# An audio tower on one core: a written-out order for all sixteen turns, and a PSUM bank per job and turn

## The edit

The start list, the recurring list and the end list of each engine are replaced by one list that names every step of all sixteen turns. In TensorE's list each entry also carries the first PSUM bank of its job in that turn; the old table of banks stays for the path for other inputs (turns 16 to 31, not run here). The steps, their instructions and the waits that their data and buffers need are as before; the waits for banks follow from the new order and banks. The diff, with the lists cut to their starts and two stretches of the end of TensorE's:

```diff
-        PRE, POST = 6, 3
         ORDER = {
-            "pe": ("ffn.g_2:6 A.dpre:1 C.c:3 att.nb1:5 att.nb0:5 att.cen:4 ffn.o:6 att.var:4 att.proj:5 B.c:2 "
...
+            "pe": ("prep.qkvp:0/0 prep.w0:0/1 prep.w1:0/0 A.xT:0/2 prep.w2:0/4 B.xT:0/6 A.xT:1/4 B.xT:1/0 "
+                    "B.dpre:0/6 A.dpre:0/2 A.z:0/2 A.c:0/6 A.b:0/2 A.s:0/2 B.z:0/2 B.b:0/6 B.s:0/2 A.dpre:1/4 "
...
+                    "ffn.h1_2:13/4 ffn.h2_1:13/2 att.s0:14/6,0 D.s:15/4 D.c:15/0 ffn.h2_2:13/4 ffn.gT:13/6 "
+                    "att.y0:14/7 ffn.g_0:13/0 att.cen:15/6 ffn.g_1:13/0 att.var:15/7 ffn.g_2:13/2 att.s2:14/0,6 "
...
+                    "att.nrow:15/5 ffn.h2_0:14/0 ffn.h1_2:14/2 att.nb0:15/6 att.nb1:15/4 ffn.h1_1:14/0 "
+                    "att.proj:15/4 ffn.h2_1:14/0 ffn.cen:15/5 ffn.h2_2:14/6 ffn.gT:14/4 ffn.var:15/2 ffn.g_0:14/2 "
+                    "ffn.rh:15/4 ffn.g_1:14/2 ffn.h1_0:15/0 ffn.lg:15/4 ffn.h1_1:15/2 ffn.h2_0:15/0 ffn.g_2:14/4 "
...
+            "act": ("prep.l2:0 B.x:0 A.x:0 prep.l3:0 A.exp:0 B.exp:0 A.ln:0 B.ln:0 A.decay:0 B.decay:0 prep.l5:0 "
...
+            "sp": ("prep.l1:0 prep.l4:0 prep.l0:0 A.load:0 B.load:0 A.load:1 B.load:1 A.load:2 B.swap:0 B.load:2 "
...
-        FIRST = {
-            "pe": ("prep.w0:0 prep.w1:0 A.xT:0 prep.w2:0 A.dpre:0 B.xT:0 A.z:0 A.b:0 A.s:0 prep.qkvp:0 A.c:0 "
...
-            "act": ("A.x:0 A.exp:0 A.ln:0 B.x:0 A.decay:0 prep.l2:0 B.exp:0 B.ln:0 A.x:1 B.decay:0 A.exp:1 A.ln:1 "
...
-            "sp": ("B.load:0 A.load:0 A.swap:0 A.load:1 B.swap:0 B.load:1 A.swap:1 prep.l0:0 A.load:2 B.swap:1 "
...
-        LAST = {
...
-        BANK = dict([
+        SPARE = dict([
...
-        def turns(who):
-
-            lags = entries(ORDER[who])
-            return [(w, i - lag) for i in range(PRE, NG - POST) for w, lag in lags if 0 <= i - lag < NG]
-
-        MAIN = {who: entries(FIRST[who]) + turns(who) + entries(LAST[who], NG) for who in ORDER}
+        MAIN = {who: entries(ORDER[who]) for who in ORDER}
...
+        BANK = {(w, g): b for w, b in SPARE.items() for g in range(NG, 2 * NG)}
+        for entry in ORDER["pe"].split():
+            step_, banks_ = entry.split("/")
+            w_, g_ = step_.split(":")
+            BANK |= {(job, int(g_)): int(b) for job, b in zip(PAIRED.get(w_, (w_,)), banks_.split(","))}
...
-                here = range(BANK[w_], BANK[w_] + JOBS[w_][0])
+                here = range(BANK[w_, g_], BANK[w_, g_] + JOBS[w_][0])
...
-        def out_of(job):
-
-            return ring[:, BANK[job]:BANK[job] + JOBS[job][0]]
+        def out_of(job, g):
+
+            return ring[:, BANK[job, g]:BANK[job, g] + JOBS[job][0]]
```

More of the change, by code:

```diff
@@ L187, in audio_tower @@
         flag_i = sb("flag_i", [1, 1], I32)
-        PRE, POST = 6, 3
         ORDER = {
[20 rows of a table removed]
-        }
-        FIRST = {
[56 rows of a table removed]
-        }
-        LAST = {
[118 rows of a table removed]
-        }
-        BANK = dict([
[317 rows of a table added]
+        }
+        SPARE = dict([
             *((job, 0) for job in "A.dpre ffn.o att.n2 A.z A.s att.s01 A.c C.z ffn.h2_1 att.s30 ffn.h2_2 B.gen C.gen D.gen".split()),
@@ L444, in audio_tower, with entries @@
             IN_ORDER += [(w_.split()[0], f"{u_}.{w_.split()[1]}") for w_ in steps_]
-        def entries(text, end=0):
-            return [(w, int(g) + end) for w, g in (entry.split(":") for entry in text.split())]
-        def turns(who):
-            lags = entries(ORDER[who])
-            return [(w, i - lag) for i in range(PRE, NG - POST) for w, lag in lags if 0 <= i - lag < NG]
-        MAIN = {who: entries(FIRST[who]) + turns(who) + entries(LAST[who], NG) for who in ORDER}
+        def entries(text):
+            return [(w, int(g)) for w, g in (entry.split("/")[0].split(":") for entry in text.split())]
+        MAIN = {who: entries(ORDER[who]) for who in ORDER}
         for who, steps_ in MAIN.items():
             assert len(set(steps_)) == len(steps_)
-        last_ssm = max(i for i, (w, g) in enumerate(MAIN["dve"]) if w[0] in UNITS)
-        MAIN["dve"].insert(last_ssm + 1, ("prep.flags", NG - 1))
-        MAIN["pe"].insert(MAIN["pe"].index(("ffn.h2_2", NG - 1)), ("prep.flag", NG - 1))
-        MAIN["dve"].insert(MAIN["dve"].index(("ffn.hidw2", NG - 1)), ("prep.again", NG - 1))
         JOBS["prep.flag"] = (1, "dve prep.again")
-        BANK["prep.flag"] = BANK["ffn.rh"]
         for k_ in range(LAYERS):
@@ L535, in halves, with qk_made @@
             return ap.rearrange("p (b c) -> p b c", b=2)
-        def qk_made(i):
-            return out_of("att.qk")[:, :, i * COLS // 2:(i + 1) * COLS // 2]
+        def qk_made(i, g):
+            return out_of("att.qk", g)[:, :, i * COLS // 2:(i + 1) * COLS // 2]
         def columns(ap, u):
@@ L765, in ssm @@
                     need(g, *x_read(u), back=1)
-                    a.activation(xs[u][:, 0:2], out_of(f"{u}.xT")[:, :, 0:COLS], ACT.Copy).then_inc(me, 1)
+                    a.activation(xs[u][:, 0:2], out_of(f"{u}.xT", g)[:, :, 0:COLS], ACT.Copy).then_inc(me, 1)
                 if s == "exp":
                     need(g, f"pe {u}.dpre")
-                    o = out_of(f"{u}.dpre")[:, :, 0:WIDE[u]]
+                    o = out_of(f"{u}.dpre", g)[:, :, 0:WIDE[u]]
                     if g < NG:
@@ L801, in norm @@
                     need(g, f"dve {u}.hn", back=1)
-                    a.activation(rstd[w][:], out_of(f"{u}.cen")[:, 0, 0:COLS], ACT.Square).then_inc(me, 1)
+                    a.activation(rstd[w][:], out_of(f"{u}.cen", g)[:, 0, 0:COLS], ACT.Square).then_inc(me, 1)
                 if s == "lnv":
                     need(g, f"pe {u}.var")
-                    a.activation(rstd[w][:], out_of(f"{u}.var")[:, 0, 0:COLS], ACT.Ln, bias=eps_col[:]).then_inc(me, 1)
+                    a.activation(rstd[w][:], out_of(f"{u}.var", g)[:, 0, 0:COLS], ACT.Ln, bias=eps_col[:]).then_inc(me, 1)
                 if s == "rstd":
@@ L815, in attention @@
                     for b in range(2):
-                        ins = a.activation(halves(qk_sq[:, b]), qk_made(b), ACT.Square, bias=bqk_col[:, b:b + 1])
+                        ins = a.activation(halves(qk_sq[:, b]), qk_made(b, g), ACT.Square, bias=bqk_col[:, b:b + 1])
                     ins.then_inc(me, 1)
@@ L827, in attention @@
                         ins = a.activation(v1[KROW:KROW + 1, 2 * b:2 * b + 2, :, 0:HD + 1].rearrange("o q h d -> o (q h) d"),
-                                           out_of("att.vs")[KROW - 32 * b:KROW - 32 * b + 1, 0, 0:4 * H * (HD + 1)].rearrange(
+                                           out_of("att.vs", g)[KROW - 32 * b:KROW - 32 * b + 1, 0, 0:4 * H * (HD + 1)].rearrange(
                                                "o (h d) -> o h d", d=HD + 1), ACT.Copy)
@@ L835, in attention @@
                     a.activation(pm[q % 2][h][0:TOUT].rearrange("m a j n -> m a (j n)"),
-                                 out_of(f"att.s{q}{h}")[0:TOUT, :, 0:COLS], ACT.Square,
+                                 out_of(f"att.s{q}{h}", g)[0:TOUT, :, 0:COLS], ACT.Square,
                                  bias=two_col[0:TOUT], scale=0.5 ** 0.5).then_inc(me, 1)
@@ L841, in attention @@
                     need(g, "pe att.nrow", f"dve att.att{q // 2}", back=1)
-                    a.activation(yT[:, q], out_of(f"att.y{q}")[:, 0, 0:2 * TOUT], ACT.Copy).then_inc(me, 1)
+                    a.activation(yT[:, q], out_of(f"att.y{q}", g)[:, 0, 0:2 * TOUT], ACT.Copy).then_inc(me, 1)
                 if s == "nln":
@@ L845, in attention @@
                     need(g, "pe att.nb0", "pe att.nb1", back=1)
-                    a.activation(y_rec[:], out_of("att.nrow")[:, 0, 0:2 * TOUT], ACT.Ln).then_inc(me, 1)
+                    a.activation(y_rec[:], out_of("att.nrow", g)[:, 0, 0:2 * TOUT], ACT.Ln).then_inc(me, 1)
                 if s == "rec":
@@ L855, in experts @@
                     need(g, "pe ffn.lg", back=1)
-                    a.activation(rh[0:2 * RH, :], out_of("ffn.rh")[0:2 * RH, 0, 0:COLS], ACT.Relu, bias=rb1_col[:]).then_inc(me, 1)
+                    a.activation(rh[0:2 * RH, :], out_of("ffn.rh", g)[0:2 * RH, 0, 0:COLS], ACT.Relu, bias=rb1_col[:]).then_inc(me, 1)
                 if s == "prexp":
@@ L869, in experts @@
                     for h in range(2):
-                        ins = a.activation(hid1[:, h], out_of(f"ffn.h1_{k}")[:, h, 0:COLS], ACT.Relu,
+                        ins = a.activation(hid1[:, h], out_of(f"ffn.h1_{k}", g)[:, h, 0:COLS], ACT.Relu,
                                            bias=b1_col[:, h, k:k + 1])
@@ L876, in experts @@
                     need(g, f"dve ffn.hidw{(k - 1) % NEP}", back=0 if k else 1)
-                    a.activation(hid2[:], out_of(f"ffn.h2_{k}")[:, :, 0:COLS], ACT.Relu, bias=b2_col[:, k:k + 1]).then_inc(me, 1)
+                    a.activation(hid2[:], out_of(f"ffn.h2_{k}", g)[:, :, 0:COLS], ACT.Relu, bias=b2_col[:, k:k + 1]).then_inc(me, 1)
                 if s == "gateT":
@@ L882, in experts @@
```

(32 more changed lines are left out.)

## The program it belongs to

```python
def ssm_layer(x, A_log, Dp, W_dbc, W_dt, b_dt):
    A = -exp(A_log)
    delta, Bm, Cm = split(einsum('ble,ce->blc', x, W_dbc), [1, 1 + 64])
    delta = softplus(einsum('blr,er->ble', delta, W_dt) + b_dt)
    dA, dBx = exp(delta[..., None] * A), (delta * x)[..., None] * Bm[:, :, None, :]
    hs = associative_scan(h' = h * dA + dBx)
    return einsum('blen,bln->ble', hs, Cm) + Dp * x

def attn(x):                       # 8 heads of 8 channels
    qn, kn = normalized q * 8**0.5 * temperature, normalized k * 8**0.25
    y = 0.5 * (qn.kn)**2 @ v1 + 8**0.5 * (qn.kn) @ v1 + 8 * sum(v1)   # v1 = [1, v] / N
    return (y[1:] / y[0]) @ Wproj.T + bproj

def ffn(x):                        # 6 experts, the best 2 of each token
    logits = softmax(relu(x @ router_w1 + b) @ router_w2 + b)
    top_w, top_i = top_k(logits, 2)
    each expert: relu(relu(x @ w1 + b1) @ w2 + b2) @ w3 + b3
    return sum of the two chosen, weighted by softmax(top_w)

h = three ssm layers, pooled by 2 after the first two
h = h + attn(layernorm(h))
h = h + ffn(layernorm(h))
```

## Where the time went without the edit

| what | before |
|---|---|
| time, median of 3 | 780.29 us (777.36 to 786.83) |
| time of the profiled execution | 785.5 us |
| span of the profiled execution | 783.7 us |
| PE busy (matmuls) | 684.3 us, 87% |
| DVE busy | 612.8 us, 78% |
| ACT busy | 523.8 us, 67% |
| POOL busy | 333.3 us, 43% |
| chain that ended last, by engine | PE 64%, DVE 15%, ACT 11%, issue 3%, ACTq 3%, DMA 2%, POOL 1% |
| mean granted clock of TensorE | 0.943 of 2.4 GHz |

### Profiler output for the unedited kernel

One profiled execution on the slowest core, in us unless ns is written; L12 is line 12 of the kernel. 1 busy time (PEld: TensorE's weight loads), 2 busy tenths in 40 slices (PEclk: granted clock), 3 DMA queues, 4 the chain that ended last, 5 costly groups with the idle time before them and its releaser, 6 DMA issues.

```text
span 783.7 us, 18705 instructions
## 1 busy us (share of the span) xinstructions
PE 684.3 (87%) x7686; PEld 318.6 (41%) x7686; DVE 612.8 (78%) x1079; ACT 523.8 (67%) x930; POOL 333.3 (43%) x291
## 2 busy tenths in 40 slices
PE   4576689899999999999999998989999998887974
PEld 2222234344444444444444443434444434333321
DVE  6479989889898989898989898988888885744130
ACT  1153476869787887878787868686877757666331
POOL 6156562646454546464546444271545352211000
PEclk9877899999999999999999999999999999999565
DMA  3223211112021211112020202112101001000001
GB/s 77 51 64 77 60 46 30 26 31 57 19 57 29 47 39 46 41 28 58 23 62 20 66 14 62 41 25 60 47 17 30 2 14 24 6 11 1 11 0 25
DMA packets 79875, 28.31 MB, mean 36 GB/s; under 512 B 71588, under 2 KB 79780, under 8 KB 79780
## 3 DMA queue, kind: packets, MB, share of 16 engines
q1 hardware_dynamic: 71904, 26.08, 14.4%
q10 hardware_dynamic: 7875, 0.94, 0.8%
HBM read 13.28 MB, written 3.05 MB: 21 GB/s over the span
## 4 chain that ended last, share of the span: by engine, by line
PE 64%; DVE 15%; ACT 11%; issue 3%; ACTq 3%; DMA 2%; POOL 1%; SPq 0%; DVEq 0%
PE ring L1004 17%; ACT pm L835 7%; PE ring L1074 6%; PE ring L1061 5%; PE ring L1160 4%; PE ring L1011 3%; PE ring L1015 3%; PE ring L1132 3%; PE ring L1036 3%; PE ring L1141 2%; PE ring L1123 2%; PE ring L977 2%; ACTq L898 2%; PE ring L1029 2%; PE ring L1098 2%
## 5 line engine op out<-in xcount | busy, mean ns | idle before, releaser
L835 ACT ACTIVATE pm<-ring,two_col 93x744 f32<-93x744 f32 x128 | 105.7, 871 | 14.3 <-PE ring L1061 12.7
L1436 DVE TENSOR_TENSOR hidw<-hid,ring 128x744 f32<-128x744 f32 x48 | 44.5, 926 | 33.3 <-PE ring L1123 25.3
L1061 PE MATMUL ring<-q_exp,qk 32*93 32x372 f32 x512 | 58.3, 524 | 12.3 <-ACT pm L835 8.7
L1074 PE MATMUL ring<-pm,v 97*32 97x93 f32 x2048 | 53.8, 251 | 8.8 <-ACT pm L835 7.8
L691 POOL TENSOR_TENSOR h_in<-base_D,carry_D 128x372 f32<-128x372 f32 x16 | 17.0, 1060 | 100.6 <-DVE base_D L1322 100.6
L687 POOL TENSOR_TENSOR du_A<-delta_A,x_A 128x744 f32<-128x744 f32 x16 | 38.2, 2385 | 47.7 <-ACT delta_A L783 32.5
L870 ACT ACTIVATE hid<-ring,b_col 128x372 f32<-128x372 f32 x96 | 49.0, 562 | 7.1 <-PE ring L1141 7.1
L1074 PEld LDWEIGHTS ring<-pm,v 97*32 97x32 f32 x2048 | 42.3, 112 | 26.9 <-ACT pm L835 18.2
L877 ACT ACTIVATE hid<-ring,b_col 128x744 f32<-128x744 f32 x48 | 42.1, 877 | 13.2 <-PE ring L1132 8.6
L709 POOL TENSOR_TENSOR q_exp<-qk,mask_q 128x1488 f32<-128x1488 f32 x16 | 42.9, 2680 | 17.0 <-DVE qk L1372 16.8
L1132 PE MATMUL ring<-hid,w 64*64 64x372 f32 x384 | 43.7, 527 | 5.8 <-ACT v L827 3.3
(11 more groups left out here) (277 smaller groups left out, 1819.9 us busy)
## 6 DMA issues: line engine op xcount, KB each, us to landing
xin_A<-in_x_dram SPq DMA_DIRECT2D x62, 93.0 KB
xin_B<-in_x_dram SPq DMA_DIRECT2D x62, 93.0 KB
x_A<-x_A SPq DMA_DIRECT2D x32, 93.0 KB, 2.5
x_B<-x_B SPq DMA_DIRECT2D x32, 93.0 KB, 2.2
x_C<-x_C SPq DMA_DIRECT2D x32, 93.0 KB, 2.6
out_dram<-osb SPq DMA_DIRECT2D x15, 186.0 KB
x_D<-x_D SPq DMA_DIRECT2D x32, 46.5 KB, 1.9
w<-in_L_ffn_expert_w_dram SPq DMA_DIRECT2D x6, 48.0 KB
```

Source lines behind the costliest of these rows:

```text
L835: a.activation(pm[q % 2][h][0:TOUT].rearrange("m a j n -> m a (j n)"), out_of(f"att.s{q}{h}")[0:TOUT, :, 0:COLS], ACT.Square, bias=two_col ...
L1061: ins = mm(o[h][0:TOUT, b, 0:COLS], qk[r:r + 32, 1, q * TOUT:(q + 1) * TOUT], q_exp[r:r + 32, q].rearrange("p j n -> p (j n)"), start=True ...
L1074: ins = mm(o[32 * j:32 * j + 32, 0, h * TOUT:h * TOUT + TOUT], rows[:, at:at + 32], pm[q % 2][h][:, b, j, :], start=(b == 0), stop=(b == 1 ...
L1436: tt(hidw[k][:], hid2[:], out_of(f"ffn.g_{k}")[:, :, 0:COLS], ALU.mult).then_inc(me, 1)
```

## Timing with the edit

Run time went up by 13.9%.

| | before | after |
|---|---|---|
| time, median of 10 | 780.79 us (777.36 to 786.83) | 891.12 us (884.77 to 900.34) |
| span of the profiled execution | 783.7 us | 891.3 us |
| mean granted clock of TensorE | 0.943 | 0.914 |

The ratio is 1.1391, with a 95% interval of 1.1348 to 1.1435: slower. Some 110 us were added by a change that adds no instruction.

A forecast was written before the change was run, and what follows sets the result against it. The prediction counted TensorE's idle time, since TensorE carries 64% of the chain that ended last. Savings at start, middle and end gave 780.3 - 2 - 7 - 9 = 762 us, range 744 to 779.

The forecast's parts named there:

- the sum: Whole kernel: savings in TensorE's idle time, 780.3 - 2 - 7 - 9 = 762 us, with no instruction added or removed.
- all three stretches: First 130 us, 130 to 620 us, and from 690 us on: savings of 2, 7 and 9 us claimed.
- Start: First 130 us, TensorE idle 42.8 us: later constants no longer interrupt turns 1 and 2, 2 us saved.
- about level for turn 0: Attention constants' loads go ahead of A's and B's first copies, partly inside ScalarE's waits, but A comes late: no net change.
- Middle: 130 to 620 us: a bank chosen per turn and an order of its own avoid waits for banks, 7 us saved.
- three waits of 13.8 us: TensorE's largest, 130 to 620 us, 5.4 + 5.2 + 3.2 us; two are scores and experts awaiting banks ScalarE must read.
- End: From 690 us, TensorE idle 24.5 us: interleaving experts 14 and 15 fills a third, 8 us, higher clock perhaps 1 more.
- The way to be slower, 796 us: Late first copies and both turn-1 transposes before the first projection shift the pipeline about 16 us, never recovered; slower: 0.08.

## Afterwards

### Why the prediction was wrong

The forecast was 762 us and the kernel took 891. The main cause of the measured outcome is that the new order makes the turns longer: from the first to the last output of the third layer the fifteen intervals took 682.9 us in place of 606.7. The largest single part of that is a cost the sum had no term for: VectorE's steps that read only SBUF now start behind GpSimd's tensor steps and are held until those end. The old order's meeting of a scan with a GpSimd step, seen in seven turns, had VectorE first and held GpSimd. With GpSimd's steps cut to a quarter of their columns the changed kernel lost 39.3 us of its turns and fell from 1.139 to 1.092 of the time before, while the turns of the old order stayed at 607 us under the same cut. The second part is the start: the first output of the third layer came 37 us later.

- **"No instruction goes or is added ... so the sum is about TensorE's idle time."** This premise failed first. The instructions are the same, their durations aren't: VectorE was busy 644.0 us instead of 612.8, TensorE 716.1 instead of 684.3. VectorE's went back to 612.7 us with GpSimd's steps cut. TensorE's idle time, which the sum let shrink in all three stretches, grew by 75.8 us, in part because TensorE waited for the late VectorE. Its busy time grew where waits lowered its clock: after one idle stretch of 5.92 us it worked 4.5 us at a granted clock of 0.50 (1.2 GHz), where the middle of the old kernel was at 1.00 throughout. As a rough estimate from the mean granted clocks, 684.3 us at 0.943 would be 706 us at 0.914, so the clock accounts for some two thirds of the 31.8 us; the rest isn't explained.
- **Start: "about level for turn 0", 2 us saved.** The prediction saw that the first copies come late and let turn 0 come out level. The first output of the third layer came at 128.8 us, 37.1 us later. The loads were read as if they could hide. But SyncE issued constants up to 29.1 us and only then x of turn 1, whose transpose stands ahead of turn 0's first projection in TensorE's list, and that projection began at 46.6 us. This is read from the chain, not tested apart. The new start with the old order behind it took 832.6 us, 53 more than before; with the old start ahead of the new turns, and the loads behind the swaps, the kernel took 849.3 us, 33 less than with the new start.
- **Middle: 7 us saved on three waits of 13.8 us.** Waits on ScalarE did fall in this stretch, from 14.9 to 11.9 us. But waits on DMAs rose from 1.1 to 21.7 us and on VectorE from 3.2 to 19.0: the new order took 3 us off waits of at most 1.1 us and added 39 us of others, of up to 5.9 us. A bank per job and turn in the old order alone gave 0.8% (772.4 us), about the 7 us hoped for, but the turns of that run were only 2.3 us shorter than before, so it isn't shown that the gain came from these waits. The loads of x issued ahead of the swaps (the DMAs that exchange the halves of a unit's x) cost the old order 32 us; in the new order, putting them behind returned 8.5 us at most, and TensorE's waits in this stretch stayed at 56.8 us (57.6 with the loads ahead).
- **End: 9 us saved.** In the last 94 us TensorE's idle time went from 24.5 to 22.4 us. From the last output to the end it was 79.6 us after and 85.3 before, but kernels that kept the old end took 73.6 to 85.3 us for this stretch and those with the new end 74.6 to 79.6: no gain that can be told from the scatter.
- **The way to be slower, 796 us.** It named the right place, the first projection behind both transposes of turn 1, and the right property, a pipeline that doesn't recover a late start. It put the late start at 16 us where 37 were measured, and it left the turns as they were, which was the larger part.

What stays open: with GpSimd's steps cut to a quarter, the old start and the swaps ahead of the loads, the new order still needs 23 us more than the old order with the same cut (799.6 and 776.2). In that run TensorE waits 10.3 us between 130 and 620 us for the swap of D (the third layer's x); the rest wasn't isolated. Nor was VectorE's blocking separated by a run of its own from the quicker GpSimd results that the cut brings. With the cut in the changed kernel TensorE's waits on VectorE in this stretch fell from 19.0 to 10.0 us and those on GpSimd from 5.0 to 3.2, which speaks for the blocking.

### What to carry to other kernels

When an order is rewritten, the durations of before don't carry over: look which VectorE steps with two SBUF inputs stand beside which GpSimd steps, and which of the two starts first. In the meetings read here the second one paid, so where a pair can't be kept apart, let the engine with time to spare come second, as the old order did. Follow each issuing queue at the start as a list of its own, and ask which x the first matmul stands behind. Price a new order by what each transfer and each step will now meet, not only by the waits it is meant to remove.

### What the runs showed of the hardware that was not expected

- A VectorE step of 93x48 numbers with both inputs in SBUF took 0.20 us in the median of the kernel before and 1.34 us in that of the kernel after; in one turn of the kernel after two such steps ended 0.06 and 0.07 us after a GpSimd instruction that had begun first. A step of 128x744 numbers that reads one input from PSUM kept its time (928 ns before and after). With GpSimd's steps cut to a quarter VectorE was busy 31 us less in the changed kernel, and 42 us less with the old start and the swaps ahead.
- Which engine is held depends on which starts first: in the kernel before a scan of VectorE kept its 1.70 us, and the GpSimd step that began 0.30 us after it took 2.99 us in place of 1.79.
- In the middle of a busy stretch TensorE's clock fell after a single wait: after 5.92 us without work the next 4.5 us ran at 0.50 of full speed, 1.2 GHz, and eight matmuls of 64x372 took a median of 850 ns each where the eight of the same shape before the wait took 472. The Trainium skill, page "TensorE: Matmul & The Clock Gate", section "HAM oscillation — how this bites in real kernels", tells of a matmul kernel whose waits for DMAs bring the clock down again and again. The trace agrees with the kind of event, by the row of 0.50.
- SyncE needed 4.56 us to issue four loads of x in one turn of the kernel after, and a swap whose data was ready 0.8 us after the first of them began was issued 6.6 us after that beginning, behind the four loads and another swap.
